# A depthwise convolution on TensorE: chunks of 8 rows instead of 16, a matmul loop of 576 calls instead of 2304, one table of diagonal weights

## The chip, the cores and the metric

The program runs on one core of a Trainium2 chip. Its engines are TensorE (PE; its weight loads are listed apart, as PEld), VectorE (DVE), ScalarE (ACT), GpSimd (POOL) and SyncE (SP), with 16 DMA engines that move data between the chip's memory (HBM) and the on-chip buffers. The metric is the device time of one execution of the whole program, in microseconds.

## The reference, cut to what matters

Four layers run over a float32 image batch `x` of 16 images, 32 channels and 256 x 256 pixels. Each layer is `x = x + layer(group_norm(x))`: a spectral layer, a directional scan, a depthwise convolution whose weights are made anew for every image, and a gated attention layer. The change touches the third alone:

```python
def _L2_conv_ref(x, w1, b1, w2, b2):
    b, c, h, w = x.shape
    pooled = x.mean(axis=(2, 3))
    hdn = jax.nn.relu(pooled @ w1 + b1)
    kernels = (hdn @ w2 + b2).reshape(b, NK, K, K)          # NK = 32 channels, K = 3
    xg = x[:, :NK].reshape(1, b * NK, h, w)
    wgt = kernels.reshape(b * NK, 1, K, K)
    out = lax.conv_general_dilated(xg, wgt, window_strides=(1, 1), padding=[(1, 1), (1, 1)],
                                   feature_group_count=b * NK, ...)
    return out.reshape(b, NK, h, w)
...
x = x + _L2_conv_ref(_gn(x), ...)
```

So each channel of each image is convolved with its own 3 x 3 kernel, nine multiply-adds per pixel. The kernel folds the group norm into the weights, adds the residual as 1 to the middle tap, and fills the border with the channel's mean (which the norm turns into zero).

## The kernel before

The program is a chain of phases; between two phases all engines meet at a barrier. The phase in question is `depthwise_phase` (lines 1062 to 1206 of the profile's numbering). It runs from about 7085 us to 8772 us of the span, between `kernels_phase`, which makes the weights `kern`, and the statistics for the group norm of the fourth layer.

**Tiling.** The 128 partitions are 4 image quarters (`Q`) times 32 channels (`C`). A quarter has 64 rows (`QR`). The 64 rows are cut into `ND` = 4 chunks of `RD` = 16 rows, and each chunk into `SD` = 2 parts of 8 rows; a part of 8 rows in all four quarters is 128 x 2048 output values and fills half of the on-chip sums `ps` (`dw_ps`). There are `NS` = 8 parts to an image. `tile` (`dw_tile`) has four slots, one for each chunk of an image, each of 18 rows (16 and one above and below).

**The matmuls.** A depthwise convolution has no sum over channels, so the weights stand as 32 x 32 diagonal matrices in `diag` (`dw_diag`), nine per image and two sets of them (`u`, for this image and the next). For each part PE runs 9 taps x 4 row pairs (`j`) x 4 quarters (`q`) = 144 matmul calls of 32 x 32 weights by 32 x 512 pixels (line 1174). A float32 call becomes two MATMUL and two LDWEIGHTS instructions in the trace: 16 images x 8 parts x 144 calls x 2 = 36,864 of each. On PE the loop is `pe.Fori(0, NB // 2)` with two images written out in it: 2 x 8 x 144 = 2304 calls. With the waits and register steps one turn of it is 9,262 instructions as built (9,216 of MATMUL and LDWEIGHTS, and 46 others).

**Who waits for whom.** The order is written by hand and kept by counting semaphores.

- SP loads: for each chunk `k` it waits until the chunk that was in the slot is convolved (`conved`), and issues four DMAs, one per quarter, of 576 KB each (544 KB at the image's edges; line 1096). Each row of a channel is a piece of 1 KB.
- DVE writes the border values (`pad`, lines 1115 to 1119), the diagonal weights (`weigh`, line 1107) and takes the statistics of each finished part (`count`, four instructions, line 1127; `aggregate` at the image's end). For the next image the weights and the border of its first chunk are written at chunk 2 of this one.
- PE waits for weights (`diag_ready`), loads (`t_full`), border (`padded`) and a free half of the sums (`evac`).
- ACT copies a finished part from `ps` to `out` with the bias added (line 1195) and issues its four stores of 256 KB (line 1200).

Of the kernel before, what the change touches and what calls it, by code (L numbers as in the profile page):

```python
# [12 lines left out]
P = 128  # L13
C = 32
# [32 lines left out]
def wait_alone(eng, sem, value, passed):  # L47


    eng.wait_ge(sem, value)  # L50
    eng.sem_inc(passed, 1)
# [1001 lines left out]
                act.activation(hid[:, :], ps[:, 0, 0:NB], ACT.Relu, bias=b1[:, 0:1]).then_inc(s["hid"], 1)  # L1053


RD = 16
ND = QR // RD
SD = RD // 8
PITCH = 264
COL = 4  # L1060

# [1 line left out]
def depthwise_phase(nc, top, NB, x2, kern, shift, mean, io, x3, mv):  # L1063
# [2 lines left out]

    NS = ND * SD
    with Phase(nc) as mem:  # L1070
        sb = lambda n, s: mem.enter_context(nc.sbuf_tensor("dw_" + n, s, F32))
        tile = sb("tile", [P, ND, RD + 2, PITCH])
        out = sb("out", [P, 4, Q, 512])
        eye = sb("eye", [P, C])
        diag = sb("diag", [P, 2, TAPS, C])
        bias = sb("bias", [P, 2, 1])
        bns, agg = sb("bns", [P, NS * Q, 6]), sb("agg", [P, 2])
        ps = mem.enter_context(nc.psum_tensor("dw_ps", [P, 2, Q, 512], F32))
# [1 line left out]
        passed, pe_passed = sem("passed"), sem("pe_passed")  # L1080
        small, diag_ready, padded, conved, evac, stat = sem("small"), sem("diag_ready"), sem("padded"), sem("conved"), sem("evac"), sem("stat")
        agg_done, bias_ready = sem("agg"), sem("bias_ready")
        t_full, o_out = [sem(f"t_full{i}") for i in range(ND)], [sem(f"o_out{i}") for i in range(4)]
        with nc.Block() as block:
            @block.sync
            def _(sp):
                loads(sp, small, [(eye[:, :], io["eye_qc"])])
                with sp.Fori(0, NB) as b:
                    for k in range(ND):
                        sp.wait_ge(conved, b * NS + (k + 1) * SD)  # L1090
                        for q in range(Q):
                            r0 = 1 if (q, k) == (0, 0) else 0
                            r1 = RD + 1 if (q, k) == (Q - 1, ND - 1) else RD + 2
                            src = bass.AP(x2.tensor, (b * C * HW) + W + (q * QR + k * RD + r0 - 1) * W,
                                          [[HW, C], [W, r1 - r0], [1, W]])
                            sp.dma_start(tile[C * q:C * q + C, k, r0:r1, COL:COL + W], src).then_inc(t_full[k], 16)

            @block.vector
            def _(dve):
                dve.wait_ge(small, 16)  # L1100
                dve.sem_inc(stat, 4)
                dve.sem_inc(agg_done, 1)

                def weigh(b, u):

                    dve.wait_ge(conved, b * NS + 1)
                    dve.tensor_tensor(diag[:, u, :, :], eye[:, :].unsqueeze(1).to_broadcast([P, TAPS, C]),
                                      kern[:, b, :].unsqueeze(2).to_broadcast([P, TAPS, C]), ALU.mult).then_inc(diag_ready, 1)

                def pad(b, k):  # L1110

                    wait_alone(dve, conved, b * NS + (k + 1) * SD, passed)
                    m = mean[:, bass.ds(b, 1)]
                    if k == 0:
                        dve.tensor_copy(tile[0:C, 0, 0, COL:COL + W], m[0:C, :].to_broadcast([C, W])).then_inc(padded, 1)
                    if k == ND - 1:
                        dve.tensor_copy(tile[P - C:P, k, RD + 1, COL:COL + W], m[P - C:P, :].to_broadcast([C, W])).then_inc(padded, 1)
                    sides = tile[:, k, :, COL - 1:COL + W + 1:W + 1]
                    dve.tensor_copy(sides, m.unsqueeze(2).to_broadcast([P, RD + 2, 2])).then_inc(padded, 1)

                def count(b, s):

                    dve.wait_ge(evac, b * NS + s + 3)
                    if s == 0:
                        dve.wait_ge(agg_done, 2 * b + 1)
                    for q in range(Q):
                        last = dve.bn_stats(bns[:, s * Q + q, :], out[:, s % 4, q, :])  # L1127
                    last.then_inc(stat, 1)

                def aggregate(b):  # L1130
                    wait_alone(dve, stat, b * NS + NS + 4, passed)
                    dve.bn_aggr(agg[:, :], bns[:, :, :].rearrange("p n s -> p (n s)")).then_inc(agg_done, 1)
                    dve.wait_ge(agg_done, 2 * b + 2)
                    dve.tensor_copy(mv[:, b, :], agg[:, :]).then_inc(agg_done, 1)

                def image(b, u, last):
                    for k in range(ND):
                        if k < 2:
                            pad(b, k + 2)
                        elif not last:  # L1140
                            if k == 2:
                                weigh(b + 1, 1 - u)
                            pad(b + 1, k - 2)
                        for s in range(SD):
                            count(b, k * SD + s)
                    aggregate(b)

                weigh(0, 0)
                for k in range(2):
                    pad(0, k)  # L1150
                with dve.Fori(0, NB // 2 - 1) as pair:
                    for u in range(2):
                        image(pair * 2 + u, u, False)
                for u in range(2):
                    image(NB - 2 + u, u, u == 1)

            @block.tensor
            def _(pe):
                pe.sem_inc(conved, NS)
                with pe.Fori(0, NB // 2) as pair:  # L1160
                    for u in range(2):
                        b = pair * 2 + u
                        pe.wait_ge(diag_ready, b + 1)
                        for k in range(ND):
                            pe.wait_ge(t_full[k], b * (16 * Q) + 16 * Q)
                            pe.wait_ge(padded, b * (ND + 2) + (ND + 2 if k == ND - 1 else k + 2))
                            for s in range(SD):
                                wait_alone(pe, evac, b * NS + k * SD + s + 1, pe_passed)
                                for n in range(TAPS):
                                    dy, dx = n // 3, n % 3  # L1170
                                    for j in range(4):
                                        for q in range(Q):
                                            row = 8 * s + 2 * j + dy
                                            last = nc.tensor.matmul(ps[C * j:C * j + C, s, q, :].rearrange("p (r w) -> p r w", w=W),  # L1174
                                                                    diag[C * q:C * q + C, u, n, :],
                                                                    tile[C * q:C * q + C, k, row:row + 2, COL - 1 + dx:COL - 1 + dx + W],
                                                                    start=(n == 0), stop=(n == TAPS - 1), tile_position=(C * q, C * j))
                                last.then_inc(conved, 1)

            @block.scalar  # L1180
            def _(act):
                act.sem_inc(evac, 2)
                for done in o_out:
                    act.sem_inc(done, 64)
                with act.Fori(0, NB // 2) as pair:
                    for u in range(2):
                        b = pair * 2 + u
                        act.wait_ge(evac, b * NS + 2)
                        act.activation(bias[:, u, :], shift[:, bass.ds(b, 1)], ACT.Copy).then_inc(bias_ready, 1)
                        act.wait_ge(bias_ready, b + 1)  # L1190
                        for s in range(NS):
                            act.wait_ge(conved, b * NS + NS + s + 1)
                            act.wait_ge(o_out[s % 4], b * (16 * NS) + 64 * (s // 4 + 1))
                            act.wait_ge(stat, b * NS + s + 1)
                            act.activation(out[:, s % 4, :, :].rearrange("p q n -> p (q n)"), ps[:, s % 2, :, :].rearrange("p q n -> p (q n)"),  # L1195
                                           ACT.Identity, bias=bias[:, u, :]).then_inc(evac, 1)
                            act.wait_ge(evac, b * NS + s + 3)
                            for j in range(4):
                                dst = bass.AP(x3.tensor, b * (C * HW) + (8 * s + 2 * j) * W, [[QR * W, C], [C * QR * W, Q], [1, 512]])
                                act.dma_start(dst, out[C * j:C * j + C, s % 4, :, :]).then_inc(o_out[s % 4], 16)  # L1200
                for done in o_out:
                    act.wait_ge(done, NB * (16 * NS) + 64)
# [496 lines left out]
```

## Time and profile before

| | us |
|---|---|
| median of 3 runs (11234.41 to 11242.62) | 11235.25 |
| the profiled execution | 11249.84 |
| its span | 11248.1 |
| the depthwise phase in it, 7085 to 8772 | 1687 |
| PE busy with the matmuls of line 1174 in it | 1361.8 |
| DVE busy in it | 359.02 |
| ACT busy in it | 255.00 |

The trace is one execution. Busy times are sums over instructions; "idle before ... <-X" is the time for which an engine stood idle ahead of an instruction, and what ended that. "issue" stands where no wait of the program explains the idle time: the engine had not been given its next instruction. The DMA view lists queues; q8 and q14 are not data but "instruction" queues, on which engines fetch their program: q8 in packets of 16 KB (4.95 MB in 302 packets in the phase), q14 in packets of 8 KB. An instruction is 64 bytes, so a 16 KB packet is 256 instructions, which are 128 MATMUL and 128 LDWEIGHTS; the 73,728 such instructions of the phase are 4.72 MB.

### The profile page before, as it was taken

The page shows a single profiled execution, that of the slowest core. Times are in us where ns is not written, and L with a number is a line of the kernel's source. Part 1 is how long each engine was busy: PE and PEld are TensorE (multiplying, and loading weights), DVE is VectorE, ACT ScalarE, POOL GpSimd, SP SyncE. Part 2 cuts the span into 40 slices and gives each one's busy share as a digit, 9 for nine tenths or more (in the row PEclk, how much of TensorE's full clock was granted, in tenths as well). Part 3 has the DMA queues.
Part 4 walks back from the last instruction along what each step waited for, and adds up shares of the span by engine and source line. Part 5 has one row for each costly group of instructions (what it writes and reads, how often), then busy time and mean ns, then how long its engine had stood idle before and what let it go on. Part 6 is the DMA issues. An engine that isn't in the chain of part 4 may idle for free. (4 is left out here: it accounts for less than half of the span.)

```text
span 11248.1 us, 229371 instructions
## 1 busy us (share of the span) xinstructions
PE 8935.4 (79%) x94534; PEld 4401.8 (39%) x94534; DVE 8464.4 (75%) x8708; ACT 3351.1 (30%) x2364; POOL 393.2 (3%) x661
## 2 busy tenths in 40 slices
PE   8788858888888868888888888788888578888886
PEld 4443323333333323333333333445545344444443
DVE  7567769999999979999999999222222577777774
ACT  4310024444444411111211211111111345545542
POOL 0001100000000000000000000000000011111111
PEclk9889979999999989999999999899898799899988
DMA  9689978888888654444444444677776388888887
GB/s 324 214 259 349 352 173 225 223 223 222 218 220 234 202 196 133 130 134 131 133 134 130 133 132 133 157 171 172 174 173 168 95 202 201 205 206 209 204 209 176
DMA packets 1665138, 2158.91 MB, mean 192 GB/s; under 512 B 699348, under 2 KB 1305751, under 8 KB 1638935
## 3 DMA queue, kind: packets, MB, share of 16 engines
q1 hardware_dynamic: 1443094, 1600.93, 55.0%
q10 hardware_dynamic: 143872, 272.68, 7.6%
q0 software_dynamic: 77568, 277.40, 7.1%
q8 instruction: 361, 5.91, 0.2%
q14 instruction: 243, 1.98, 0.1%
HBM read 1457.07 MB, written 693.64 MB: 191 GB/s over the span
## 5 line engine op out<-in xcount | busy, mean ns | idle before, releaser
L1174 PE MATMUL dw_ps<-dw_tile,dw_diag 32*32 32x512 f32 x36864 | 1361.8, 645 | 322.4 <-issue 303.2
L699 PE MATMUL ve_ps<-ve_S,held_w_dir 128*128 128x512 f32 x2048 | 1142.8, 641 | 493.6 <-DVE ve_S L685 487.2
L1127 DVE BATCH_NORM_STATS2 dw_bns<-dw_out 128x6 f32<-128x512 f32 x512 | 316.5, 681 | 1318.1 <-ACT dw_out L1195 1318.1
L674 DVE TENSOR_TENSOR_SCAN ho_S<-ho_gate,ho_xn 128x1024 f32<-128x1024 f32 x512 | 1141.5, 2271 | 88.3 <-ACT ho_xn L906 47.0
L674 DVE TENSOR_TENSOR_SCAN ve_S<-ve_gate,ve_xn 128x1024 f32<-128x1024 f32 x512 | 1145.5, 2279 | 72.1 <-DMA ve_gate<-gates 46.5
L1174 PEld LDWEIGHTS dw_ps<-dw_tile,dw_diag 32*32 32x32 f32 x36864 | 850.4, 106 | 833.0 <-issue 621.1
L699 PE MATMUL ho_ps<-ho_S,held_w_dir 128*128 128x512 f32 x2048 | 1148.6, 645 | 0.0
L680 DVE TENSOR_TENSOR_SCAN ho_M<-ho_gate,ho_S 128x1024 f32<-128x1024 f32 x512 | 1145.4, 2279 | 0.7
L680 DVE TENSOR_TENSOR_SCAN ve_M<-ve_gate,ve_S 128x1024 f32<-128x1024 f32 x512 | 1145.4, 2279 | 0.0
L700 PE MATMUL ve_ps<-ve_M,held_w_neg 128*128 128x512 f32 x2048 | 1113.4, 627 | 0.0
L700 PE MATMUL ho_ps<-ho_M,held_w_neg 128*128 128x512 f32 x2048 | 1108.7, 624 | 0.0
L1437 PE MATMUL ga_ps<-ga_rows,ga_w_att 32*32 32x512 f32 x28672 | 1027.5, 618 | 98.1 <-issue 52.2
L696 PE MATMUL ho_ps<-ho_pb_in,keep_ident 128*128 128x512 f32 x1024 | 604.2, 674 | 618.0 <-DVE ho_S L685 617.8
L783 ACT ACTIVATE ve_img<-ve_ps 128x1024 f32<-128x1024 f32 x256 | 491.9, 1921 | 1329.2 <-PE ve_ps L700 1329.2
L699 PEld LDWEIGHTS ve_ps<-ve_S,held_w_dir 128*128 128x128 f32 x2048 | 392.1, 202 | 1114.2 <-issue 604.9
L1437 PEld LDWEIGHTS ga_ps<-ga_rows,ga_w_att 32*32 32x32 f32 x28672 | 569.2, 104 | 475.2 <-issue 288.9
L895 ACT ACTIVATE ho_y<-ho_ps,held_bias 128x1024 f32<-128x1024 f32 x256 | 285.3, 1114 | 1433.2 <-DVE ho_y L937 1411.7
L1578 DVE TENSOR_TENSOR ga_x_res<-ga_x_res,ga_f 128x2048 f32<-128x2048 f32 x128 | 293.5, 2293 | 497.4 <-DMA ga_x_res<-x 496.6
L1195 ACT ACTIVATE dw_out<-dw_ps,dw_bias 128x2048 f32<-128x2048 f32 x128 | 252.0, 1968 | 1382.3 <-PE dw_ps L1174 1382.3
L699 PEld LDWEIGHTS ho_ps<-ho_S,held_w_dir 128*128 128x128 f32 x2048 | 426.7, 208 | 563.0 <-issue 563.0
L700 PEld LDWEIGHTS ho_ps<-ho_M,held_w_neg 128*128 128x128 f32 x2048 | 420.0, 205 | 553.3 <-issue 553.3
L596 PE MATMUL iv_psI<-iv_fw,iv_Z 128*128 128x512 f32 x1024 | 545.8, 683 | 101.2 <-DVE iv_xin L640 88.5
(169 smaller groups left out, 9733.9 us busy)
## 6 DMA issues: line engine op xcount, KB each, us to landing
ve_gate<-gates SPq DMA_DIRECT2D x518, 512.0 KB, 5.7
sp_xin<-x SPq DMA_DIRECT2D x128, 1024.0 KB, 9.2
iv_xin<-x SPq DMA_DIRECT2D x128, 1024.0 KB, 13.9
x<-iv_xin POOLq DMA_DIRECT2D x128, 1024.0 KB, 9.0
ve_img<-x SPq DMA_DIRECT2D x64, 2048.0 KB
pb<-ve_img SPq DMA_DIRECT2D x64, 2048.0 KB
ho_x_in<-x SPq DMA_DIRECT2D x256, 512.0 KB
ho_pb_in<-pb SPq DMA_DIRECT2D x256, 512.0 KB, 3.9
```

The lines of the kernel that those rows point to most:

```text
L596: last = nc.tensor.matmul(psI[:, (2 * op) % 4 + h, :, :].rearrange("p o w -> p (o w)"), Z[:, u, op, h * P:(h + 1) * P], fw[:, :, :].rearra ...
L674: dve.tensor_tensor_scan(flat(S[:, d, :], r), flat(gate[d], r), flat(xn, r), 0.0, ALU.mult, ALU.add).then_inc(step, 1)
L680: last = dve.tensor_tensor_scan(flat(M[:, d, :], r), flat(gate[d], r), flat(S[:, d, :], r), 0.0, ALU.mult, ALU.min)
L696: nc.tensor.matmul(out.rearrange("p (r q l) -> p r q l", q=Q, l=QR), extra[0], extra[1][:, k * rows:(k + 1) * rows, :, :], start=True, sto ...
L699: nc.tensor.matmul(out, w_pos[:, first + d, :], S[:, d, e], start=(d == 0 and extra is None), stop=False)
L700: last = nc.tensor.matmul(out, w_neg[:, first + d, :], M[:, d, e], start=False, stop=(d == 1))
L783: act.activation(img[:, u, :, j * LN:(j + 1) * LN].rearrange("p h l -> p l h"), ps[:, j % 4, :, :].rearrange("p k (l r) -> p (k l) r", r=H ...
L895: act.activation(y[:, k % 2, :], ps[:, k % 4, :, :].rearrange("p k n -> p (k n)"), ACT.Relu, bias=t["bias1"][:, 0:1]).then_inc(evac, 1)
L1127: last = dve.bn_stats(bns[:, s * Q + q, :], out[:, s % 4, q, :])
L1174: last = nc.tensor.matmul(ps[C * j:C * j + C, s, q, :].rearrange("p (r w) -> p r w", w=W), diag[C * q:C * q + C, u, n, :], tile[C * q:C * ...
L1437: last = nc.tensor.matmul(ps[C * j:C * j + C, q, :].rearrange("p (r w) -> p r w", w=W), w_att[C * q:C * q + C, d, :], rows[C * q:C * q + C ...
L1578: dve.tensor_tensor(x, x, fm, ALU.add).then_inc(done, 1)
```

## The change

A chunk is now 8 rows and is the part: `RD` = 8, `ND` = `NS` = 8. `tile` keeps four slots, now of 10 rows, and chunk `k` goes to slot `k % 4`, so that SP's eight groups of four loads per image are of 320 KB each (288 KB at the edges) and run at most four chunks ahead instead of four chunks of double size. PE's loop is an outer one over the 16 images and an inner one of two turns, each turn four chunks: 4 x 144 = 576 calls. As built the inner loop has 2,315 instructions: 2,304 of MATMUL and LDWEIGHTS and 11 others. `diag` has one set of weights: `weigh` for the next image waits until the last chunk of this one is convolved, and stands, with the border of the next image's fourth chunk, ahead of the last `count`. DVE's loop is one image instead of two. ACT's instructions are the same.

```diff
-RD = 16
+RD = 8
 ND = QR // RD
-SD = RD // 8
+SLOTS = 4
...
-        tile = sb("tile", [P, ND, RD + 2, PITCH])
+        tile = sb("tile", [P, SLOTS, RD + 2, PITCH])
-        diag = sb("diag", [P, 2, TAPS, C])
+        diag = sb("diag", [P, TAPS, C])
...
-                        sp.wait_ge(conved, b * NS + (k + 1) * SD)
+                        sp.wait_ge(conved, b * NS + k + 1)
...
-                            sp.dma_start(tile[C * q:C * q + C, k, r0:r1, COL:COL + W], src).then_inc(t_full[k], 16)
+                            sp.dma_start(tile[C * q:C * q + C, k % SLOTS, r0:r1, COL:COL + W], src).then_inc(t_full[k % SLOTS], 16)
...
-                def weigh(b, u):
-                    dve.wait_ge(conved, b * NS + 1)
+                def weigh(b):
+                    wait_alone(dve, conved, b * NS + SLOTS, passed)
...
-                def image(b, u, last):
+                def image(b, last):
                     for k in range(ND):
-                        if k < 2:
-                            pad(b, k + 2)
-                        elif not last:
-                            if k == 2:
-                                weigh(b + 1, 1 - u)
-                            pad(b + 1, k - 2)
-                        for s in range(SD):
-                            count(b, k * SD + s)
+                        if k == ND - 1 and not last:
+                            weigh(b + 1)
+                            pad(b + 1, SLOTS - 1)
+                        count(b, k)
+                        if k + SLOTS < ND:
+                            pad(b, k + SLOTS)
+                        elif k < ND - 1 and not last:
+                            pad(b + 1, k + SLOTS - ND)
                     aggregate(b)
...
-                pe.sem_inc(conved, NS)
-                with pe.Fori(0, NB // 2) as pair:
-                    for u in range(2):
-                        b = pair * 2 + u
-                        pe.wait_ge(diag_ready, b + 1)
-                        for k in range(ND):
-                            pe.wait_ge(t_full[k], b * (16 * Q) + 16 * Q)
-                            pe.wait_ge(padded, b * (ND + 2) + (ND + 2 if k == ND - 1 else k + 2))
-                            for s in range(SD):
-                                wait_alone(pe, evac, b * NS + k * SD + s + 1, pe_passed)
-                                for n in range(TAPS):
+                pe.sem_inc(conved, SLOTS)
+                with pe.Fori(0, NB) as b:
+                    wait_alone(pe, diag_ready, b + 1, pe_passed)
+                    with pe.Fori(0, ND // SLOTS) as two:
+                        for u in range(SLOTS):
+                            n = b * ND + two * SLOTS + u
+                            pe.wait_ge(t_full[u], b * (16 * Q * ND // SLOTS) + two * (16 * Q) + 16 * Q)
+                            pe.wait_ge(padded, b * ND + two * SLOTS + (u + 1))
+                            wait_alone(pe, evac, n + 1, pe_passed)
+                            for tap in range(TAPS):
...
```

On PE, at the start of the depthwise loop, the program before stands like this; the rows go on in this way for 16 groups of 144 calls (REGISTER_ALU rows set up the count that a wait compares with, ISA rows are register steps of the loop and its waits):

```order
L1160 ISA
L1165 ISA
L1166 ISA
L50 ISA
L1174 MATMUL dw_ps<-dw_tile,dw_diag 32x512 x144
L50 REGISTER_ALU
L1174 MATMUL dw_ps<-dw_tile,dw_diag 32x512 x144
L1166 REGISTER_ALU
```

At the same place now, whole, with both branches back:

```order
L1166 ISA
L1170 ISA
L1177 MATMUL dw_ps<-dw_tile,dw_diag 32x512 x144
L1170 REGISTER_ALU
L1177 MATMUL dw_ps<-dw_tile,dw_diag 32x512 x144
L1170 REGISTER_ALU
L1177 MATMUL dw_ps<-dw_tile,dw_diag 32x512 x144
L1170 REGISTER_ALU
L1177 MATMUL dw_ps<-dw_tile,dw_diag 32x512 x144
L1166 REGISTER_ALU
L1166 COMPARE_AND_BRANCH
L1164 REGISTER_ALU
```

PE now goes back after 4 groups instead of 16: the phase has 32 turns instead of 8.

On DVE, in the second half of an image before (the weights and first borders of the next image, statistics of parts 4 to 7, `aggregate`):

```order
L1107 TENSOR_TENSOR dw_diag<-dw_eye,kern 128x288
L50 REGISTER_ALU
L1115 ISA
L1115 COPY dw_tile<-mean 32x256
L1119 COPY dw_tile<-mean 128x18x2
L1123 REGISTER_ALU
L1127 BN_STATS dw_bns<-dw_out 128x6 x8
L50 REGISTER_ALU
L1119 COPY dw_tile<-mean 128x18x2
```

And now at the image's end (statistics of part 6, a border, then the weights, a border, and the statistics of part 7):

```order
L1133 BN_STATS dw_bns<-dw_out 128x6 x4
L50 REGISTER_ALU
L1124 COPY dw_tile<-mean 128x10x2
L50 REGISTER_ALU
L1107 ISA
L1107 TENSOR_TENSOR dw_diag<-dw_eye,kern 128x288
L1124 COPY dw_tile<-mean 128x10x2
L1129 REGISTER_ALU
L1133 BN_STATS dw_bns<-dw_out 128x6 x4
```

The weights moved from four parts ahead of the image's end to the point where its last part has been convolved.

## Rows read from the trace of the kernel before

**Rows 1.** The page's group of line 1174: busy us, mean ns | idle before.

```profile
L1174 PE MATMUL dw_ps<-dw_tile,dw_diag 32*32 32x512 f32 x36864 | 1361.8, 645 | 322.4 <-issue 303.2
```

**Rows 2.** Waits, 7085 to 8772 us: engine, line, waited for: us in total, times, longest.

```profile
ACT dw_out L1195 <- PE dw_ps L1174: 1382.3, 128, 37.1
...
PE dw_ps L1174 <- issue: 303.2, 112, 7.7
...
PE dw_ps L1174 <- DMA dw_tile<-x: 18.9, 1, 18.9
```

**Rows 3.** One loop turn: us, busy of PE, PEld, DVE, ACT, POOL, PEclk, DMA, GB/s.

```profile
7319.00:7527.50 208.50, 168.56 (x4608) 108.94 (x4608) 44.91 (x83) 31.90 (x18) 0.00 (x0) 0.91 0.72 173
```

**Rows 4.** Waits of PE in that turn.

```profile
PE dw_ps L1174 <- issue: 39.9, 14, 7.7
```

**Rows 5.** Timeline of PE: start, us, instructions [idle before]. Turn starts: 7319.15.

```profile
7319.15 1.12 PE L1174 MATMUL dw_ps<-dw_tile,dw_diag 32*32 32x512 f32 x24 [3.16 <-issue]
7327.98 27.64 PE L1174 MATMUL dw_ps<-dw_tile,dw_diag 32*32 32x512 f32 x766 [7.71 <-issue]
7359.82 23.52 PE L1174 MATMUL dw_ps<-dw_tile,dw_diag 32*32 32x512 f32 x637 [4.20 <-issue]
7387.07 20.14 PE L1174 MATMUL dw_ps<-dw_tile,dw_diag 32*32 32x512 f32 x510 [3.73 <-issue]
...
7492.04 4.46 PE L1174 MATMUL dw_ps<-dw_tile,dw_diag 32*32 32x512 f32 x128 [0.89 <-issue]
...
7533.11 2.71 PE L1174 MATMUL dw_ps<-dw_tile,dw_diag 32*32 32x512 f32 x33 [4.16 <-issue]
...
7745.94 10.66 PE L1174 MATMUL dw_ps<-dw_tile,dw_diag 32*32 32x512 f32 x242 [7.63 <-issue]
...
8371.83 6.28 PE L1174 MATMUL dw_ps<-dw_tile,dw_diag 32*32 32x512 f32 x128 [3.04 <-issue]
```

**Rows 6.** Timeline of all engines behind the turn's last part.

```profile
7316.15 2.34 SPq L1096 DMA_DIRECT2D dw_tile<-x  x4
...
7318.15 1.89 ACTq L1200 DMA_DIRECT2D x<-dw_out  x4
```

**Rows 7.** DMA, 7085 to 8772: queue, kind: packets, MB, share of 16 engines.

```profile
q1 hardware_dynamic: 150545, 149.96, 41.5%
q10 hardware_dynamic: 73519, 133.89, 28.6%
q8 instruction: 302, 4.95, 1.3%
```

**Rows 8.** DMA of the gate and attention phase, 9664 to 9975 us; then its busy row.

```profile
q1 hardware_dynamic: 22069, 44.54, 66.9%
q0 software_dynamic: 5755, 18.87, 18.2%
q14 instruction: 18, 0.15, 0.2%
...
9664.00:9975.00 311.00, 253.36 (x5720) 143.26 (x5719) 234.54 (x230) 155.17 (x106) 36.69 (x70) 0.89 0.85 204
```

**Rows 9.** DMA of one depthwise turn, 7523.5 to 7732.9: its only instruction queue.

```profile
q8 instruction: 38, 0.62, 1.3%
```

**Rows 10.** DMA of one turn of the second scan loop, 5127.1 to 5317.3: the same.

```profile
q14 instruction: 5, 0.04, 0.1%
```

**Rows 11.** The view of `dw_tile` and `dw_diag`: duration ns min/median/max, first and last start.

```profile
L1096 SPq DMA_DIRECT2D dw_tile<-x x256: 316/358/4012, 7085.8 to 8684.9; - x128
L1119 DVE COPY dw_tile<-mean x64: 180/200/221, 7086.2 to 8713.2; 128x36 f32 x56, 128x36 f32<-128x36 f32 x8
...
DMA to landing us min/median/max: 5.4/11.2/17.6
...
L1107 DVE TENSOR_TENSOR dw_diag<-dw_eye,kern x16: 437/441/459, 7085.6 to 8636.6; 128x288 f32<-128x288 f32 x16
```

More of the change, by code:

```diff
@@ L1063, in depthwise_phase @@
 def depthwise_phase(nc, top, NB, x2, kern, shift, mean, io, x3, mv):
-    NS = ND * SD
+    NS = ND
     with Phase(nc) as mem:
         sb = lambda n, s: mem.enter_context(nc.sbuf_tensor("dw_" + n, s, F32))
-        tile = sb("tile", [P, ND, RD + 2, PITCH])
+        tile = sb("tile", [P, SLOTS, RD + 2, PITCH])
         out = sb("out", [P, 4, Q, 512])
         eye = sb("eye", [P, C])
-        diag = sb("diag", [P, 2, TAPS, C])
+        diag = sb("diag", [P, TAPS, C])
         bias = sb("bias", [P, 2, 1])
@@ L1082, in depthwise_phase @@
         agg_done, bias_ready = sem("agg"), sem("bias_ready")
-        t_full, o_out = [sem(f"t_full{i}") for i in range(ND)], [sem(f"o_out{i}") for i in range(4)]
+        t_full, o_out = [sem(f"t_full{i}") for i in range(SLOTS)], [sem(f"o_out{i}") for i in range(4)]
         with nc.Block() as block:
@@ L1102, in _ @@
                 dve.sem_inc(agg_done, 1)
-                def weigh(b, u):
-                    dve.wait_ge(conved, b * NS + 1)
-                    dve.tensor_tensor(diag[:, u, :, :], eye[:, :].unsqueeze(1).to_broadcast([P, TAPS, C]),
+                def weigh(b):
+                    wait_alone(dve, conved, b * NS + SLOTS, passed)
+                    dve.tensor_tensor(diag[:, :, :], eye[:, :].unsqueeze(1).to_broadcast([P, TAPS, C]),
                                       kern[:, b, :].unsqueeze(2).to_broadcast([P, TAPS, C]), ALU.mult).then_inc(diag_ready, 1)
                 def pad(b, k):
-                    wait_alone(dve, conved, b * NS + (k + 1) * SD, passed)
+                    u = k % SLOTS
+                    wait_alone(dve, conved, b * NS + k + 1, passed)
                     m = mean[:, bass.ds(b, 1)]
+                    edges = [tile[:, u, :, COL - 1:COL + W + 1:W + 1]]
+                    fill = [m.unsqueeze(2).to_broadcast([P, RD + 2, 2])]
                     if k == 0:
-                        dve.tensor_copy(tile[0:C, 0, 0, COL:COL + W], m[0:C, :].to_broadcast([C, W])).then_inc(padded, 1)
+                        edges.append(tile[0:C, u, 0, COL:COL + W])
+                        fill.append(m[0:C, :].to_broadcast([C, W]))
                     if k == ND - 1:
-                        dve.tensor_copy(tile[P - C:P, k, RD + 1, COL:COL + W], m[P - C:P, :].to_broadcast([C, W])).then_inc(padded, 1)
-                    sides = tile[:, k, :, COL - 1:COL + W + 1:W + 1]
-                    dve.tensor_copy(sides, m.unsqueeze(2).to_broadcast([P, RD + 2, 2])).then_inc(padded, 1)
+                        edges.append(tile[P - C:P, u, RD + 1, COL:COL + W])
+                        fill.append(m[P - C:P, :].to_broadcast([C, W]))
+                    for edge, value in zip(edges, fill):
+                        last = dve.tensor_copy(edge, value)
+                    last.then_inc(padded, 1)
                 def count(b, s):
@@ L1146, in image @@
                     aggregate(b)
-                weigh(0, 0)
-                for k in range(2):
+                weigh(0)
+                for k in range(SLOTS):
                     pad(0, k)
-                with dve.Fori(0, NB // 2 - 1) as pair:
-                    for u in range(2):
-                        image(pair * 2 + u, u, False)
-                for u in range(2):
-                    image(NB - 2 + u, u, u == 1)
+                with dve.Fori(0, NB - 1) as b:
+                    image(b, False)
@@ L1157, in _ @@
+                image(NB - 1, True)
             @block.tensor
             def _(pe):
-                pe.sem_inc(conved, NS)
-                with pe.Fori(0, NB // 2) as pair:
-                    for u in range(2):
-                        b = pair * 2 + u
-                        pe.wait_ge(diag_ready, b + 1)
-                        for k in range(ND):
-                            pe.wait_ge(t_full[k], b * (16 * Q) + 16 * Q)
-                            pe.wait_ge(padded, b * (ND + 2) + (ND + 2 if k == ND - 1 else k + 2))
-                            for s in range(SD):
-                                wait_alone(pe, evac, b * NS + k * SD + s + 1, pe_passed)
-                                for n in range(TAPS):
[L1170 to L1178, printed above, removed]
@@ new lines, in _ @@
+                pe.sem_inc(conved, SLOTS)
[8 more added lines that the diff above has]
+                            for tap in range(TAPS):
+                                dy, dx = tap // 3, tap % 3
+                                for j in range(4):
+                                    for q in range(Q):
+                                        row = 2 * j + dy
+                                        last = nc.tensor.matmul(ps[C * j:C * j + C, u % 2, q, :].rearrange("p (r w) -> p r w", w=W),
+                                                                diag[C * q:C * q + C, tap, :],
+                                                                tile[C * q:C * q + C, u, row:row + 2, COL - 1 + dx:COL - 1 + dx + W],
+                                                                start=(tap == 0), stop=(tap == TAPS - 1), tile_position=(C * q, C * j))
+                            last.then_inc(conved, 1)
@@ L1191, in _ @@
                         for s in range(NS):
-                            act.wait_ge(conved, b * NS + NS + s + 1)
+                            act.wait_ge(conved, b * NS + SLOTS + s + 1)
                             act.wait_ge(o_out[s % 4], b * (16 * NS) + 64 * (s // 4 + 1))
```

## Prediction, made before the changed kernel was run

> **What bounds the kernel now.** The change touches one phase, and the program's phases meet at barriers, so what the phase loses or gains is lost or gained by the program. I read the waits of the phase first [rows 2]: ACT waits 1382.3 us for PE's sums, and PE waits for a load once, 18.9 us, at the very start. No engine keeps PE waiting after that; PE is the bound. But PE is busy only 1361.8 of the 1687 us, and 303.2 us of its idle time is "issue": it had no instruction [rows 1, 2]. The queue rows say why. In the phase 302 packets of 16 KB came in on PE's instruction queue, 4.95 MB [rows 7], a little more than the phase's whole instruction stream of 4.72 MB: the 9,262 instructions of a turn are fetched anew each turn. In the gate and attention phase PE also runs a loop, two rounds of 352 calls, 1,366 instructions as built, and ran 5,720 MATMULs of it in 311 us with no packet on that queue at all [rows 8]. So a loop of 1,366 instructions stays on the chip, and one of 9,262 does not.
>
> The timeline shows what a fetch costs. Undisturbed, 128 MATMULs (one 16 KB packet of program) take 4.46 us [rows 5]. The idle pieces stand at multiples of 128 MATMULs, of two sorts. At the **branch back** PE stands 3.16 us for the packet with the loop's head, runs 24 MATMULs, and stands again, 7.71 us, for the next one [rows 5]; that second one falls on the load burst which the turn's last part has just released (four loads issued from 7316.15, four stores from 7318.15 [rows 6]). **Within** the turn PE stands 3 to 4 us about once for every burst of four loads (4.20 and 3.73 us, 27 us apart [rows 5]): the fetch waits while the burst holds the DMA engines. One whole turn is 208.5 us: 36 x 4.46 = 160.6 at full speed, 39.9 us of issue in 14 pieces [rows 4], and the remaining 8.0 (busy 168.56 less 160.6 [rows 3]) slower running behind those pieces, 0.57 us for each.
>
> **What the change does, part by part.** The sum is on PE, per turn of the new inner loop, 32 of them.
>
> The work itself does not change: 576 calls are 1152 MATMULs, 9 x 4.46 = 40.1 us.
>
> The code: 2,315 instructions, 9.04 packets. Is it kept? The trace has a loop of 5.3 packets that is and one of 36.2 that is not; 9.04 lies between, and this decides the sign. The other engines give a hint. They fetch by 8 KB, 128 instructions. In the depthwise phase DVE's loop of 130 and ACT's of 202 instructions as built are kept: a turn has packets on q8 alone [rows 9]. In the second scan loop, where DVE's turn is 317 instructions and ACT's and SP's are 133 and 78, a turn fetches 5 packets on q14, 0.04 MB [rows 10]. That is the four blocks over which 317 instructions can lie and one ahead: a loop is fetched whole as soon as it outgrows a room of about four such blocks. If PE's room is a similar small power of two of its own 16 KB blocks, eight is the least that holds the 5.3 packets of the attention loop, which can lie over seven blocks with one ahead. The new loop lies over ten and fetches one ahead. It needs sixteen, and I take it that it is not kept, at about 6 to 1. The Trainium skill (page "Runtime: NRT & Kernel Launch", section "Instruction fetch mechanics") puts TensorE's instruction memory at 2,048 instructions, a first-in first-out store filled in blocks of 256; by it the loop does not fit and the sum below is the time. The attention loop agrees with that figure; no row here lies close enough to test it.
>
> Then every turn pays a **branch back**: 3.2 us for the first packet [rows 5], and a second piece that today is 7.71, 4.16, 7.63 or 3.04 us [rows 5], mean 5.6. The burst that it meets is now 4 x 320 KB instead of 4 x 576 KB. I leave the least, 3.04, as it is, and scale the rest by 5/9: 3.04 + 2.6 x 5/9 = 4.5. Bounds: 3.04 and 5.75.
>
> **Each of the three other chunks** releases a burst too. Today seven bursts in a turn share what the branch back leaves of the issue time: 39.9 - 3.2 - 7.7 = 29.0, or 4.1 us each. With 5/9 of the load I take 2.3 us, three times: 6.9. Bounds: 4.1 each if a burst holds a fetch up for as long as now however small it is, and 0.9 each, today's smallest piece shown [rows 5], if it fits beside one. The skill's "DMA: Bandwidth & Descriptors" (section "Queues, rings and completion order") has a DMA engine drain a whole packet, at most 64 descriptors, from one ring before it turns to the next; a 576 KB load is 36 rows of 1 KB per engine and the new one 20, so by that rule the wait shrinks with the load, as I take it. The rows show only one size of load.
>
> **Slower running** behind five pieces: 5 x 0.57 = 2.9. Bounds 2 and 5.
>
> Turn: 40.1 + 3.2 + 4.5 + 6.9 + 2.9 = 57.6 us; 32 turns 1843 us. Ahead of them stands the first load, today 15.5 us from 7085 to the first MATMUL (median landing 11.2 [rows 11]); with 5/9 of the bytes I take 11. Behind them stand ACT and DVE with the last part, 7 us, unchanged. The phase becomes 1861 us for 1687: **+174 us**. By kind: 24 more branches back at 7.7 us are +185; the eight that are there today get 26 us shorter together; 56 burst pieces of 4.1 us become 96 of 2.3, -11; slower running grows from 64 to 93 us. The two kernels would meet at 0.5 us for each burst piece.
>
> What lies beside PE: SP issues 512 loads instead of 256, 0.36 us each [rows 11], 184 us of 1687 and waiting otherwise. Loads go from 9 rows per 8 to 10 per 8: 41.5% of 1687 us x 10/9 = 778 us of the DMA engines, with 482 for stores [rows 7], 1260 in all, below 1861. A load is released three chunks, over 40 us, ahead of its use, against a landing of at most 17.6 us now [rows 11]. DVE's 64 side borders of 0.2 us [rows 11] become 128 of fewer elements, and its statistics stay; it is busy 359 us in the phase. `weigh` is the one new wait: it cannot start until the image's last chunk is convolved, and PE needs it for the next. It takes 0.44 us [rows 11], behind it on DVE are only one border and the last `count`, and PE stands 3.2 us at that same branch back. Cost nothing with that cover; without it about 1 us for each of 16 images.
>
> Against the profiled execution, 11249.8 us, the changed one would take 11,424; the median before lies 14.6 below the profiled one, so the forecast is **11,410 us**.
>
> **Rivals.**
>
> *A. The loop is kept* (faster). PE's room holds ten blocks. Then the issue pieces go: 36,864 MATMULs x 4.46/128 = 1284 us, 16 us for the uncovered `weigh`, 11 and 7 at the ends: 1318. The DMA engines would be used 1260 of these, so I add up to 80 us for waits on loads: phase 1318 to 1400, time 10,870 to 10,950. For it: the attention loop is kept. Against it: the new one is 1.7 times as long. It decides from the turn on that the loop's head is still there at the branch. 0.13.
>
> *B. The head is kept, the rest streams.* No branch-back pieces: 40.1 + 6.9 + 1.7 = 48.7, phase 1577, time 11,125. Against it: today's turns fetch more than their own length (302 packets for 288 of work), so nothing of a turn survives it. 0.04.
>
> *C. Bursts hold fetches as long as ever.* 40.1 + 3.4 + 5.75 + 12.3 + 5 = 66.6, phase 2149, time 11,697. For it: the bursts now come every chunk, each with its stores right behind, where today every second part has stores alone. 0.2.
>
> **How the numbers follow.** The forecast has 0.63, with C 0.2, A 0.13, B 0.04. The forecast's low bounds together (0.9 per chunk, 3.04, 2) give 51.1 per turn, phase 1653, time 11,200, and leave 0.03 of its chance on each of the sides of "same" and "faster". So faster 0.20, same 0.03, slower 0.77, where "same" is within 0.2%, about what a measurement here can tell. The range runs from the low bound to just short of C: 11,190 to 11,690.
>
> **What would show it.** Right: some 350 packets on q8 in the phase (32 x 11), PE's timeline with a pair of idle pieces, about 3 and 4.5 us, every 1152 MATMULs, and "issue" near 32 x 14.6 = 470 us. Wrong: under 30 packets on q8 and PE busy without a break (A); 250 or so packets and single pieces (B); three pieces of 4 us between the pairs (C). PE waiting for `diag_ready` or a load instead of "issue" would mean that I missed a new bound.

## The result, and the profile after

| | before | after |
|---|---|---|
| median | 11234.83 us (4 runs) | 11424.52 us (4 runs, 11419.21 to 11428.38) |
| profiled execution | 11249.84 | 11425.43 |
| first to last MATMUL of the phase | 7100.5 to 8765.2, 1664.7 | 7096.6 to 8959.3, 1862.7 |

The changed kernel is slower by 1.68%: ratio 1.0168, 95% interval 1.0151 to 1.0186. The forecast was 11,410 us.

The page's group of the depthwise matmuls in the changed kernel (line 1177 there), answering [rows 1]:

```profile
L1177 PE MATMUL dw_ps<-dw_tile,dw_diag 32*32 32x512 f32 x36864 | 1422.3, 666 | 454.1 <-issue 413.7
```

Waits of the phase, 7085 to 8966 us, against [rows 2]:

```profile
ACT dw_out L1198 <- PE dw_ps L1177: 1567.2, 128, 31.3
...
PE dw_ps L1177 <- issue: 413.7, 132, 5.5
DVE dw_diag L1107 <- PE dw_ps L1177: 81.2, 15, 7.4
...
PE dw_ps L1177 <- DVE dw_tile L1124: 27.1, 5, 5.7
PE dw_ps L1177 <- DMA dw_tile<-x: 13.2, 1, 13.2
```

PE still waits for no engine in any number, and still mostly for instructions: 303.2 us of issue have become 413.7. (The 27.1 us are five branches back, 5.2 to 5.7 us like many others, before whose end a border of DVE happened to finish last.) DVE now waits for PE ahead of `weigh`, at each image's end.

DMA queues from the first to the last MATMUL, against [rows 7]:

```profile
q1 hardware_dynamic: 169346, 165.13, 39.8%
q10 hardware_dynamic: 73152, 133.20, 21.8%
q8 instruction: 350, 5.73, 1.4%
```

350 packets of 16 KB: eleven for each of 32 turns. The program is fetched anew in every turn, and more of it than before.

One turn: its busy row (columns as in [rows 3]), its waits, and PE's timeline through it and into the next:

```profile
7338.00:7395.50 57.50, 44.70 (x1152) 27.27 (x1153) 10.52 (x21) 8.07 (x5) 0.00 (x0) 0.86 0.64 165
```

```profile
PE dw_ps L1177 <- issue: 13.8, 4, 5.3
```

```profile
7338.03 1.99 PE L1177 MATMUL dw_ps<-dw_tile,dw_diag 32*32 32x512 f32 x24 [5.28 <-issue]
7342.91 18.74 PE L1177 MATMUL dw_ps<-dw_tile,dw_diag 32*32 32x512 f32 x511 [2.89 <-issue]
7364.15 10.26 PE L1177 MATMUL dw_ps<-dw_tile,dw_diag 32*32 32x512 f32 x255 [2.49 <-issue]
7377.51 13.72 PE L1177 MATMUL dw_ps<-dw_tile,dw_diag 32*32 32x512 f32 x362 [3.11 <-issue]
7395.50 1.99 PE L1177 MATMUL dw_ps<-dw_tile,dw_diag 32*32 32x512 f32 x24 [4.27 <-issue]
7402.67 19.52 PE L1177 MATMUL dw_ps<-dw_tile,dw_diag 32*32 32x512 f32 x511 [5.18 <-issue]
```

The pattern of [rows 5], four times as often: at the branch back a piece, 24 MATMULs, a second piece (5.28 and 2.89, then 4.27 and 5.18 us); within the turn shown two more pieces. Over the whole phase the first piece averages 4.82 us (31 branches back, 3.62 to 5.72) and the second 3.64; the pieces within the turns come to 178.6 us, 5.6 a turn.

Behind a first piece PE also runs slower. The 24 MATMULs from 7395.50 take 1.99 us at a granted clock of 0.50, the level of 1.2 GHz; the 24 at that place in the turn of [rows 5], from 7319.15, took 1.12 us at 1.00, the level of 2.4 GHz. PE had stood idle for 4.27 us before the one and 3.16 us before the other. Of the 31 branches back 29 have 24 MATMULs of 1.99 us; the seven of the kernel before have 1.12 to 1.99.

### The profile page after: what moved, and what is told of

It is laid out like the page before. It is cut to its first block and busy times, and to the rows that moved or that the text cites. A ratio compares the mean times of both kernels' runs of the same rounds, so it can differ in the third digit from the quotient of the medians.

```text
span 11423.8 us, 230410 instructions
## 1 busy us (share of the span) xinstructions
PE 8994.0 (79%) x94534; PEld 4428.6 (39%) x94534; DVE 8467.4 (74%) x8772; ACT 3350.9 (29%) x2364; POOL 392.1 (3%) x661
## 5 line engine op out<-in xcount | busy, mean ns | idle before, releaser
L1177 PE MATMUL dw_ps<-dw_tile,dw_diag 32*32 32x512 f32 x36864 | 1422.3, 666 | 454.1 <-issue 413.7
L1177 PEld LDWEIGHTS dw_ps<-dw_tile,dw_diag 32*32 32x32 f32 x36864 | 875.1, 108 | 1000.6 <-issue 808.4
```

The lines of the kernel that those rows point to most:

```text
L1177: last = nc.tensor.matmul(ps[C * j:C * j + C, u % 2, q, :].rearrange("p (r w) -> p r w", w=W), diag[C * q:C * q + C, tap, :], tile[C * q:C ...
```

## The experiments

The theory: a turn of 2,315 instructions does not stay on the chip, and a fetch costs PE time at each branch back and at each load burst. Rival W: the single table of weights costs. Rival L: the smaller and more frequent loads cost by themselves. All comparisons are with the kernel before on the same chip; the changed kernel's 11424.52 stands beside.

**A loop that is short enough.** One line; slots and loads run two chunks ahead instead of four.

```diff
-SLOTS = 4
+SLOTS = 2
```

> The changed kernel with two slots and an inner loop of two chunks: 288 calls, 1,163 instructions as built, four turns per image; loads run at most two chunks ahead. Fetch theory (a turn of 2,315 instructions is too long to be kept and is fetched anew): the loop is now kept, fewer than 40 packets on q8 in the depthwise phase instead of 350, issue below 60 us instead of 414, phase 1320 to 1500 us by how much of the loads is uncovered, time 10,870 to 11,060. Rival W (the single table of weights, which must wait for the image's last chunk, is what costs): the same 16 waits stay, time 11,400 or more. Rival L (more and smaller loads are what costs): same loads with less lead, time above 11,425.

Measured: 10827.08 us, ratio 0.9636 (0.962 to 0.9652) to the kernel before. Waits of PE from the first to the last MATMUL (7095.7 to 8347.7), the busy row, and the DMA queues:

```profile
PE dw_ps L1177 <- DVE dw_tile L1124: 21.7, 15, 1.5
PE dw_ps L1177 <- DMA dw_tile<-x: 18.7, 16, 13.1
PE dw_ps L1177 <- issue: 4.2, 5, 3.5
```

```profile
7095.70:8347.70 1252.00, 1219.66 (x36861) 827.25 (x36864) 357.22 (x710) 252.91 (x142) 0.00 (x0) 1.00 0.97 238
```

```profile
q1 hardware_dynamic: 169363, 165.15, 66.4%
q10 hardware_dynamic: 73152, 133.20, 30.1%
q8 instruction: 5, 0.08, 0.0%
```

Same loads, same stores, same single table; 5 instruction packets instead of 350, issue 4.2 us instead of 413.7, and the granted clock 1.00 instead of 0.86. Neither W nor L can be what costs most: neither's cause was touched in their favour, and the time went down by 597 us. This is the version that beats both kernels. The run also halves the slots; the next ones leave them alone.

**How long a loop may be.** Taps of the convolution left out on PE, so that the changed loop gets shorter; the outputs then lack those taps, and the times are not those of a whole convolution. Runs with 8, 7 and 6 of 9 taps:

```diff
-                            for tap in range(TAPS):
+                            for tap in range(6):
...
-   start=(tap == 0), stop=(tap == TAPS - 1), ...
+   start=(tap == 0), stop=(tap == 5), ...
```

> The changed kernel with the ninth tap of the convolution left out on PE (512 calls, 2,059 instructions a turn as built, 8.04 packets). If PE's room is eight packets with one fetched ahead: not kept, about 10 x 32 = 320 packets on q8 in the depthwise phase. If it were sixteen or more, the changed kernel's own 2,315 would have been kept.

> The changed kernel with the last two taps left out on PE (448 calls, 1,803 instructions a turn, 7.04 packets). It lies over eight packets, with the one ahead nine: if the packet fetched ahead counts against a room of eight, not kept, some 270 to 300 packets on q8 in the phase; if only the instructions count (1,803 against 2,048), kept, fewer than 40 packets.

> The changed kernel with the last three taps left out on PE (384 calls, 1,547 instructions a turn, 6.04 packets, over seven, with the one ahead eight): kept by either reading, fewer than 40 packets on q8 in the phase and issue below 30 us.

The instruction queue between first and last MATMUL, with 8 taps, then 7, then 6:

```profile
q8 instruction: 318, 5.21, 1.3%
```

```profile
q8 instruction: 286, 4.69, 1.3%
```

```profile
q8 instruction: 6, 0.10, 0.0%
```

Ten and nine packets a turn with 2,059 and 1,803 instructions, none with 1,547. So between 6.04 and 7.04 packets a loop stops being kept. That fits the prediction's reading, eight packets of which one is taken by the fetch ahead; room for seven, with the fetch ahead not counted, would look the same.

The time shows the step as well, with slots, loads and table of weights as in the changed kernel. From the first to the last MATMUL the phase takes 1862.7 us with nine taps, 1704.2 with eight, 1580.4 with seven and 972.5 with six: each tap is a ninth of the matmuls, and the first two that go save 158 and 124 us, the third 608. PE's waits with seven taps, then with six:

```profile
PE dw_ps L1177 <- issue: 421.3, 123, 6.7
```

```profile
PE dw_ps L1177 <- DMA dw_tile<-x: 112.8, 98, 13.5
...
PE dw_ps L1177 <- issue: 9.8, 5, 4.5
```

The runs with fewer taps are single ones, but 608 against 124 us lies far outside what executions of one kernel differ by (11210.6 to 11239.3 us for nine of the kernel before on the same chip).

The Trainium skill (page "Runtime: NRT & Kernel Launch", section "Instruction fetch mechanics") gives 2,048 instructions for TensorE; the loop of 1,803 was fetched anew all the same, so for a loop the measured limit is the smaller one.

**The branches back alone.** PE's loop of the kernel before (two images written out), everything else as changed:

```diff
-                with pe.Fori(0, NB) as b:
-                    wait_alone(pe, diag_ready, b + 1, pe_passed)
-                    with pe.Fori(0, ND // SLOTS) as two:
-                        for u in range(SLOTS):
-                            n = b * ND + two * SLOTS + u
+                with pe.Fori(0, NB // 2) as pair:
+                    for par in range(2):
+                        b = pair * 2 + par
+                        wait_alone(pe, diag_ready, b + 1, pe_passed)
+                        for k in range(ND):
+                            u, two = k % SLOTS, k // SLOTS
+                            n = b * ND + k
```

> The changed kernel with PE's loop alone put back to two images written out (2304 calls, eight turns); loads, slots, borders and the single table of weights as changed. Fetch theory: 24 of 32 branches back go, each worth some 9 us of idle and 2 us of slower running, against 3 us for a load burst within a turn: phase down by 130 to 190 us, time 11,235 to 11,300. Rivals W and L: nothing of theirs is touched, time stays 11,425 within 20 us.

Measured: 11268.99 us, ratio 1.0027 (1.0016 to 1.0039). Between first and last MATMUL, 7093.0 to 8799.9:

```profile
PE dw_ps L1179 <- issue: 320.1, 144, 5.8
```

```profile
q8 instruction: 302, 4.95, 1.3%
```

So 155 of the 190 us (11424.5 - 11269.0) go with 24 branches back, 6.5 us each net, and 48 packets, two for each. Some 36 us stay. In the traces the phase is 42 us longer than before: 17 us of issue (144 pieces against 112 [rows 2]), 15 us more of PE's busy time (1377.0 against 1361.8), both left with the 8-row chunks, and this wait, which is W's:

```profile
PE dw_ps L1179 <- DVE dw_tile L1124: 9.8, 8, 1.3
```

It falls on the eight image ends at which PE no longer branches back: the border written right behind the table is what ends last there.

**The load bursts alone.** Each load reads 2 rows instead of 10; the rest of the slots keeps zeros that DVE writes once at the start, so the convolution is over other data.

```diff
-                            r1 = RD + 1 if (q, k) == (Q - 1, ND - 1) else RD + 2
+                            r1 = r0 + 2
...
+                dve.memset(tile[:, :, :, :].rearrange("p s r w -> p (s r w)"), 0.0).then_inc(blank, 1)
```

> The changed kernel with each load reading 2 rows instead of 10 (64 KB instead of 320 KB, the same number of loads); the rest of the slots keeps zeros written once at the start (about 10 us), so the convolution is over other data. Fetch theory with bursts as the price: still about 350 packets on q8, the two idle pieces within a turn (about 3.2 us each) fall below 1 us, the second piece of the branch back to about 3 us: phase 1560 to 1680, time 11,110 to 11,240. If a fetch costs the same whatever the loads are: time 11,425 to 11,440.

Measured: 11046.37 us, ratio 0.9829 (0.9813 to 0.9846): lower than expected by 64 us. The queue, the busy row, and PE's timeline over two turns:

```profile
q8 instruction: 350, 5.73, 1.7%
```

```profile
7106.20:8582.90 1476.70, 1310.34 (x36863) 894.30 (x36864) 357.04 (x708) 253.01 (x142) 0.00 (x0) 0.92 0.47 117
```

```profile
7335.28 39.84 PE L1180 MATMUL dw_ps<-dw_tile,dw_diag 32*32 32x512 f32 x1128 [1.29 <-issue]
7379.01 1.84 PE L1180 MATMUL dw_ps<-dw_tile,dw_diag 32*32 32x512 f32 x24 [3.89 <-issue]
7382.84 38.73 PE L1180 MATMUL dw_ps<-dw_tile,dw_diag 32*32 32x512 f32 x1128 [1.99 <-issue]
```

As many packets as in the changed kernel, but within a turn PE runs 1128 MATMULs without a break: with next to no loads in the way, a fetch is hidden behind the packet that runs. What is left is the branch back, 2.9 to 4.0 us and 0.9 to 2.5 us. That the data are other ones is not what does it: the last turn of the changed kernel, in which SP has no load left to issue (its last starts at 8913.7), shows the same.

```profile
8920.38 39.50 PE L1177 MATMUL dw_ps<-dw_tile,dw_diag 32*32 32x512 f32 x1128 [2.99 <-issue]
```

The loads also carried more of the slower running than the expectation gave them: PE's busy time falls by 112 us and the granted clock rises from 0.86 to 0.92.

**The table of weights.** Two tables again, filled at chunk 2 of the image before; PE's outer loop written out for two images, each with its inner loop:

```diff
+        diag = sb("diag", [P, 2, TAPS, C])
...
+                        if k == 2 and not last:
+                            weigh(b + 1, 1 - v)
...
+                with pe.Fori(0, NB // 2) as pair:
+                    for v in range(2):
+                        b = pair * 2 + v
```

> The changed kernel with two tables of weights again, written at chunk 2 of the image before; PE's outer loop has two images with an inner loop of two turns each, so the same 32 branches back. Fetch theory: the wait for the weights lies under the branch back, time 11,425 within 20 us. Rival W: the first idle piece at each of 16 image ends falls by the write and its hand-overs, time 11,350 to 11,400.

Measured: 11378.62 us, ratio 1.0122 (1.0105 to 1.0139), 46 us below the changed kernel, which is what W expected. But the run changed something else: behind the first image's inner loop PE goes straight on into the second image's code, so there are 24 branches back and not 32. The queue and a stretch of PE's timeline over that seam show it:

```profile
q8 instruction: 334, 5.47, 1.4%
```

```profile
7434.61 14.62 PE L1183 MATMUL dw_ps<-dw_tile,dw_diag 32*32 32x512 f32 x379 [2.56 <-issue]
```

16 packets fewer are two for each of eight branches back, and the 379 MATMULs are the last 362 of one loop and 17 of the next without a break. The eight that went would be 8 x 6.5 = 52 us by the long loop. So this run does not decide. A second run does, with the wait made longer: four more writes of the table, into spare buffers, ahead of the real one.

```diff
+                    for extra in range(4):
+                        dve.tensor_tensor(spare[:, extra, :, :], eye[:, :].unsqueeze(1).to_broadcast([P, TAPS, C]),
+                                          kern[:, b, :].unsqueeze(2).to_broadcast([P, TAPS, C]), ALU.mult)
```

> The changed kernel with four more writes of the table (into spare buffers) ahead of the real one, at the same place: 4 x 0.46 = 1.8 us later for each of 15 images, 28 us if nothing covers it. Fetch theory: the branch back covers it (3.2 us at least, of which the write and its hand-overs use about 1), so the time stays 11,425 within 12 us. Rival W: 11,450 to 11,460.

Measured: 11428.74 us, ratio 1.0178 (1.0164 to 1.0191) against 1.0168 (1.0151 to 1.0186) for the changed kernel. From the first to the last MATMUL the phase takes 1866.3 us against 1862.7: 1.8 us more at 15 image ends are 4 us and not 28, so the branch back covers most of the wait. The changed kernel's own trace says the same of one table: the first idle piece averages 4.86 us at the 15 image ends, where PE needs the new weights, and 4.78 us at the 16 branches back within an image, where it does not (5.02 and 4.56 us with the four extra writes). Where that cover is gone, in the short loop, the wait shows: 21.7 us for 15 images, 1.45 us each.

## Why the prediction was right, and which of its terms were off

*The code is not kept.* Right, and by the reading of the rows that decided the sign: 350 packets against "some 350", kept at 6.04 packets and not at 7.04.

*The sum per turn* was 57.6 us; 1862.7 / 32 is 58.2. That it came out so near is in part luck, as terms balanced. Idle was 14.6 in the forecast and is (413.7 + 27.1) / 32 = 13.8; running, 40.1 + 2.9 = 43.0, is 1422.3 / 32 = 44.4.

*The branch back's two pieces* were sized the wrong way round. The first, taken at 3.2 us, averages 4.82; the second, taken at 4.5, averages 3.64. The first was taken from [rows 5] as a fixed price. With light loads it is 3.46 on average, so the rest comes with the loads. Which loads, the DMA queues show in the 3 us ahead of the branch back: first the turn of [rows 5] (7313 to 7316), then the changed kernel (7329.8 to 7332.8).

```profile
q10 hardware_dynamic: 106, 0.17, 22.5%
```

```profile
q10 hardware_dynamic: 276, 0.51, 53.8%
q1 hardware_dynamic: 432, 0.41, 52.9%
```

Before, a burst came only with every second part, and ahead of the branch back there was just the end of some stores. Now the burst of the chunk before is still under way, loads (q1) and stores (q10), when the loop's head has to be fetched. The prediction counted only the burst that the turn's last part releases. That the burst before it makes the difference is argued from this overlap; no run moves it alone.

*The chunk pieces*, 6.9 us a turn, are 5.6. That their size falls with the load is borne out: for each burst released within a turn 4.5 us at 576 KB (240.0 us for 53 bursts), 1.9 at 320 KB (178.6 for 93; 2.4 with the long loop) and under 0.1 at 64 KB. The prediction's reading of the Trainium skill's page "DMA: Bandwidth & Descriptors" (section "Queues, rings and completion order") takes an engine's rows of one load as one packet. The section puts a typical packet at 9 to 17 descriptors, with which the rule alone would not tie the wait to 36 or 20 rows; the runs do not show where a DMA engine changes rings, so this reason for the fall is not shown.

*Slower running*, 2.9 us a turn, was mis-sized too, and with it the 40.1 us of work. The loop that is kept runs its 1152 MATMULs in 1219.7 / 32 = 38.1 us. Against that, PE's busy time is longer by 1.3 us for each idle piece before ((1361.8 - 1219.7) / 112) and by 1.5 us now (202.6 / 137), not by 0.57. The two errors partly cancel: 38.1 + 6.3 is the measured 44.4. The granted clock falls with it, from 0.91 in [rows 3] to 0.86.

*`weigh`* under the branch back: right for this kernel, and 1.45 us without that cover where "about 1" was written. The cover was larger than the 3.2 us that the argument counted on. With light loads the first piece is 3.78 us at image ends and 3.15 within an image; whether this is the weights or the steps of the outer loop is not shown.

*The first load*, 11 us, is 11.6. *The rest of the program* was held equal; in the two profiled executions it differs by 18 us (2482.9 and 2464.5 us from the last MATMUL to the end), which the change does not touch. So the phase grew by 194 us, first load included, where the forecast had 174, and the profiled executions differ by 176. The medians differ by 190.

*Rival A* was priced too high. The loop that is kept gave 10,827 where A said 10,870 to 10,950. Its unit, 4.46 us for 128 MATMULs [rows 5], is the price of a short piece, whose last MATMULs still have to run out; in a long piece that end is paid once. In the short loop one turn, and two turns with next to no break between them, read:

```profile
7200.44 18.86 PE L1177 MATMUL dw_ps<-dw_tile,dw_diag 32*32 32x512 f32 x576 [0.45 <-DMA dw_tile<-x]
7219.50 38.27 PE L1177 MATMUL dw_ps<-dw_tile,dw_diag 32*32 32x512 f32 x1152 [0.19 <-issue]
```

That is 32.7 and 33.2 ns a MATMUL instead of 34.8. Over the phase PE is busy 1219.7 us where A had 1284, 65 us less. And of the 80 us set aside for loads it spent 5.6 (18.7 less the first 13.1). The DMA share of 0.97 there is no ceiling: with six taps the same loads and stores ran at 1.08 and 306 GB/s, and there PE did wait for loads, 112.8 us.

## What to carry to other kernels

Count a PE loop in instructions as they are built, not in calls: a float32 call was four here, and 576 calls were 2,304. Look in the DMA view for the instruction queue within the loop: the loops of this phase were either kept whole (5 or 6 packets in the phase) or fetched whole in every turn. Of two that are fetched, the shorter was the worse one here (2,315 instructions against 9,262), since it pays the branch back more often. What a fetched loop pays depended on the loads that ran beside it. Cutting the loop below the limit paid most here, even at the cost of two slots for the loads.

## What the runs showed of the hardware that I had not expected

A loop of 1,803 instructions on PE was fetched whole each turn and one of 1,547 not at all; nothing between was tried. Each branch back of a loop that was not kept cost two packets more (48 for 24, 16 for 8). Within a turn fetched code is hidden when there are few loads (1128 MATMULs without a break). A loop written behind another is reached without the pieces of a branch back. And with the code kept, the same loads and stores ran at 238 GB/s and kept PE waiting 5.6 us, where the forecast allowed up to 80 us for it.
